# Bag rows summed by the gathering DMAs instead of by VectorE, in an embedding-bag recommendation kernel

**Trace summary.** One profiled execution on the slowest core, in us unless ns is written; L12 is line 12 of the kernel. 1 busy time (PEld: TensorE's weight loads), 2 busy tenths in 40 slices (PEclk: granted clock), 3 DMA queues, 4 the chain that ended last, 5 costly groups with the idle time before them and its releaser, 6 DMA issues.

```text
span 695.1 us, 15131 instructions; the slowest of 8 cores (692.5 to 695.1 us)
## 1 busy us (share of the span) xinstructions
PE 602.6 (87%) x5950; PEld 483.8 (70%) x5950; DVE 647.1 (93%) x450; ACT 653.8 (94%) x491; POOL 436.4 (63%) x213
## 2 busy tenths in 40 slices
PE   1888998889898889998988989999888899998986
PEld 1667767768677667676676776776766777766764
DVE  8899999999999999999999999999999999999922
ACT  3899999999999999999999999999999999999960
POOL 7888888888888888888888888588700000000000
PEclk9989999999999999999999999999999999999999
DMA  6272743544444346345445454364344334541600
GB/s 167 77 236 76 231 114 115 167 143 151 143 148 159 95 143 202 97 159 162 147 142 161 120 162 146 95 196 132 121 155 134 115 116 127 183 136 67 200 28 1
DMA packets 27735, 95.03 MB, mean 137 GB/s; under 512 B 6231, under 2 KB 8129, under 8 KB 27666
## 3 DMA queue, kind: packets, MB, share of 16 engines
q1 hardware_dynamic: 19410, 85.69, 38.2%
q0 software_dynamic: 6448, 6.67, 4.4%
q10 hardware_dynamic: 1808, 1.71, 0.9%
HBM read 94.04 MB, written 0.00 MB: 135 GB/s over the span
## 4 chain that ended last, share of the span: by engine, by line
DVE 47%; issue 22%; PE 18%; ACT 11%; DVEq 1%; DMA 1%; ACTq 0%
DVE hot_high L598 21%; DVE hot_low L598 11%; DVE planes L624 10%; ACT counts L554 8%; PE acc L408 7%; PE slots L386 5%; PE acc L412 3%; ACT planes L524 3%; DVE hot_low L617 2%; DVE bag_part L639 2%; PE hidden L453 2%; DVE high L582 1%; DVE low L588 1%; PE hidden L423 1%; DMA idx<-pair_idx 1%
## 5 line engine op out<-in xcount | busy, mean ns | idle before, releaser
L554 ACT ACTIVATE counts<-slots 128x1568 fp32r<-128x1568 uint8 x384 | 544.2, 1538 | 14.5 <-PE slots L386 13.2
L369 POOL DMA_INDIRECT rows_in<-tables,bag_idx_sb x200 | 427.2, 2136 | 61.8 <-issue 53.4
L408 PE MATMUL acc<-counts,planes 128*128 128x256 f32 x2016 | 314.0, 296 | 2.9 <-ACT feat_t L535 2.2
L386 PE MATMUL slots<-hot_low,hot_high 115*128 115x98 bf16 x3072 | 209.3, 210 | 83.6 <-ACT counts L554 60.4
L386 PEld LDWEIGHTS slots<-hot_low,hot_high 115*128 115x128 bf16 x3072 | 160.4, 99 | 170.0 <-issue 150.3
L408 PEld LDWEIGHTS acc<-counts,planes 128*128 128x128 f32 x2016 | 261.0, 191 | 5.2 <-issue 5.2
L598 DVE TENSOR_TENSOR hot_high<-iota,high 114x4096 bf16<-114x4096 uint16 x96 | 219.4, 2285 | 0.0
L598 DVE TENSOR_TENSOR hot_low<-iota,low 114x3136 bf16<-114x3136 uint16 x96 | 171.6, 1787 | 6.6 <-PE slots L386 5.2
L624 DVE TENSOR_TENSOR planes<-raw,planes 128x1792 fp32r<-128x1792 f32 x72 | 145.8, 2026 | 17.8 <-ACT planes L524 15.7
L524 ACT ACTIVATE planes<-raw 128x1792 fp32r<-128x1792 f32 x72 | 125.6, 1745 | 6.8 <-PE acc L408 6.8
L617 DVE TENSOR_SCALAR hot_low<-hot_low 50x3136 bf16<-50x3136 bf16 x96 | 93.7, 976 | 10.2
(11 more groups left out here) (32 smaller groups left out, 36.6 us busy)
## 6 DMA issues: line engine op xcount, KB each, us to landing
raw<-tables SPq DMA_DIRECT2D x72, 896.0 KB, 6.6
raw<-tables SPq DMA_DIRECT2D x24, 448.0 KB, 5.5
w<-ow_counted SPq DMA_DIRECT2D x24, 256.0 KB, 3.6
rows_in<-tables,bag_idx_sb POOLq DMA_INDIRECT x200, 4.9
idx<-pair_idx SPq DMA_DIRECT2D x12, 114.0 KB
raw<-dw_t ACTq DMA_DIRECT2D x1, 1024.0 KB, 8.3
w<-dense_t ACTq DMA_DIRECT2D x1, 512.0 KB, 4.8
w<-ow_gathered SPq DMA_DIRECT2D x4, 128.0 KB, 3.7
```

The source lines that it names most:

```text
L369: pool.indirect_dma_start(rows_in[:, m % GROUP_RING, j * D:(j + 1) * D], None, all_rows, bass.IndirectOffsetOnAxis(ap=bag_idx[:, n:n + 1], ...
L386: last = pe.matmul(slots[:, step % SLOTS, i * STRIDE:i * STRIDE + LOW], hot_high[0:K1, r % HOTS, pair // 2, :, pair % 2], hot_low[0:K1, r ...
L408: mm = pe.matmul(acc[:, 0:NB], planes[:, split % RING, first + r, :, :].rearrange("p s d -> p (s d)").bitcast(F32R), counted_row(t, a, r). ...
L554: act.activation(stored(t, k).bitcast(F32R).rearrange("p a r (i s) -> p a r i s", s=2), src, ACT.Copy) \
```

**Old kernel.**

| what | value |
|---|---|
| time, median of 3 runs | 696.29 us (695.52 to 700.03) |
| the profiled execution: span, slowest of 8 cores | 695.1 us (fastest core 692.5) |
| ScalarE busy | 653.8 us, 94% |
| VectorE busy | 647.1 us, 93% |
| TensorE (matmuls) busy | 602.6 us, 87% |
| GpSimd busy | 436.4 us, 63%, in the first 29 of 40 slices of the span |
| DMA | 95.03 MB, mean 137 GB/s |

**Computes.**

```python
# 26 tables of 12500 x 64 (f32); 2048 samples; each bag has 50 row numbers per table
dense_x = relu(relu(dense @ d_w1.T + d_b1) @ d_w2.T + d_b2)             # 2048 x 64
pooled = vmap(lambda tbl, idx: take(tbl, idx, axis=0).sum(axis=1))(emb_tables, sparse)
emb_x = transpose(pooled, (1, 0, 2)).reshape(2048, 26 * 64)
features = concatenate([dense_x, emb_x], axis=1)
y = relu(relu(features @ o_w1.T + o_b1) @ o_w2.T + o_b2)                # 2048 x 1
```

**Patch.** The ring `rows_in` and VectorE's adds are gone. `bag_part` now has four buffers of 5x64 columns: two for the even units and two for the odd ones. The first two groups of a unit are gathered into its two buffers as plain copies, the other eight with `compute_op=ALU.add`, so that the DMA adds the row to what the buffer holds. A group waits until the group before it in the same buffer has landed, and the first groups of units 2 and 3 until the unit two before has been turned. TensorE turns and sums 10 column blocks a unit instead of 5. The steps at which units are turned keep their numbers.

```diff
-GROUP_RING = 6
-ADDS = GROUPS - 1
+SETS = 2
+GROUP_ROUNDS = 2
...
 def unit_step(g):
-    return ROUND_CHUNKS * (add_round(ADDS * (g + 1) - 1) + 1)
+    return ROUND_CHUNKS * (GROUP_ROUNDS * GROUPS * (g + 1) + 1)
...
+def groups_before(m):
+    g, k = divmod(m, GROUPS)
+    return GROUPS // SETS * (g // 2) + k // SETS
+
+def set_of(m):
+    g, k = divmod(m, GROUPS)
+    return SETS * (g % 2) + k % SETS
...
-        rows_in = sb("rows_in", [P, GROUP_RING, GROUP * D], F32)
-        bag_part = sb("bag_part", [P, GROUP * D], F32)
+        bag_part = sb("bag_part", [P, 2 * SETS, GROUP * D], F32)
...
             for m in range(GATHERS * GROUPS):
-                if m >= GROUP_RING:
-                    g, k = divmod(m - GROUP_RING, GROUPS)
-                    pool.wait_ge(group_added, ADDS * g + max(k, 1))
+                g, k = divmod(m, GROUPS)
+                if k >= SETS:
+                    pool.wait_ge(set_landed[set_of(m)], 16 * GROUP * groups_before(m))
+                elif g >= 2:
+                    pool.wait_ge(gathered_summed, g - 1)
                 for n in range(m * GROUP, (m + 1) * GROUP):
                     j = n % GROUP
-                    pool.indirect_dma_start(rows_in[:, m % GROUP_RING, j * D:(j + 1) * D], None, all_rows,
-                                            bass.IndirectOffsetOnAxis(ap=bag_idx[:, n:n + 1], axis=0)) \
-                        .then_inc(group_landed[m % GROUP_RING], 16)
+                    pool.indirect_dma_start(bag_part[:, set_of(m), j * D:(j + 1) * D], None, all_rows,
+                                            bass.IndirectOffsetOnAxis(ap=bag_idx[:, n:n + 1], axis=0),
+                                            compute_op=ALU.bypass if k < SETS else ALU.add) \
+                        .then_inc(set_landed[set_of(m)], 16)
...
             def turn_gathered(g):
-                pe.wait_ge(group_added, ADDS * (g + 1))
+                for i in range(SETS):
+                    pe.wait_ge(set_landed[SETS * (g % 2) + i], 16 * GROUP * GROUPS // SETS * (g // 2 + 1))
                 if g > 0:
                     pe.wait_ge(gathered_copied, g)
-                for j in range(GROUP):
-                    mm = pe.matmul(gathered_bank, bag_part[:, j * D:(j + 1) * D], ident[:, :],
-                                   start=(j == 0), stop=(j == GROUP - 1))
+                for j in range(SETS * GROUP):
+                    i = SETS * (g % 2) + j // GROUP
+                    mm = pe.matmul(gathered_bank, bag_part[:, i, j % GROUP * D:(j % GROUP + 1) * D], ident[:, :],
+                                   start=(j == 0), stop=(j == SETS * GROUP - 1))
                 mm.then_inc(gathered_summed, 1)
...
-            def add_group(g, k):
-                m = GROUPS * g + k
-                if k == 1:
-                    dve.wait_ge(group_landed[(m - 1) % GROUP_RING], 16 * GROUP * ((m - 1) // GROUP_RING + 1))
-                    if g > 0:
-                        dve.wait_ge(gathered_summed, g)
-                else:
-                    dve.wait_ge(group_added, ADDS * g + k - 1)
-                dve.wait_ge(group_landed[m % GROUP_RING], 16 * GROUP * (m // GROUP_RING + 1))
-                before = rows_in[:, (m - 1) % GROUP_RING, :] if k == 1 else bag_part[:, :]
-                dve.tensor_tensor(bag_part[:, :], before, rows_in[:, m % GROUP_RING, :], ALU.add).then_inc(group_added, 1)
...
-                while adds < GATHERS * ADDS and add_round(adds) == r:
-                    add_group(adds // ADDS, adds % ADDS + 1)
-                    adds += 1
```

More of the change, by code:

```diff
@@ L128, in unit_step @@
 def unit_step(g):
-    return ROUND_CHUNKS * (add_round(ADDS * (g + 1) - 1) + 1)
-def add_round(n):
-    group = GROUPS * (n // ADDS) + n % ADDS + 1
-    return 2 * (group + 1)
+    return ROUND_CHUNKS * (GROUP_ROUNDS * GROUPS * (g + 1) + 1)
[5 more added lines that the diff above has]
+    return SETS * (g % 2) + k % SETS
 def schedule():
@@ L191, in build @@
         bag_idx = sb("bag_idx_sb", [P, GATHERS * BAG], I32)
-        rows_in = sb("rows_in", [P, GROUP_RING, GROUP * D], F32)
-        bag_part = sb("bag_part", [P, GROUP * D], F32)
-        base = bag_part[:, 0:GATHERS * BAG].bitcast(I32)
+        bag_part = sb("bag_part", [P, 2 * SETS, GROUP * D], F32)
+        base = bag_part[:, 0, 0:GATHERS * BAG].bitcast(I32)
         dense_out = sb("dense_out", [D + 1, NB], F32)
@@ L226, in build @@
         rows_ready = sem("rows_ready")
-        group_landed = [sem(f"group_landed{i}") for i in range(GROUP_RING)]
-        group_added = sem("group_added")
+        set_landed = [sem(f"set_landed{i}") for i in range(2 * SETS)]
         dense_loaded = sem("dense_loaded")
@@ L363, in _ @@
             for m in range(GATHERS * GROUPS):
-                if m >= GROUP_RING:
-                    g, k = divmod(m - GROUP_RING, GROUPS)
-                    pool.wait_ge(group_added, ADDS * g + max(k, 1))
+                g, k = divmod(m, GROUPS)
[3 more added lines that the diff above has]
+                    pool.wait_ge(gathered_summed, g - 1)
                 for n in range(m * GROUP, (m + 1) * GROUP):
                     j = n % GROUP
-                    pool.indirect_dma_start(rows_in[:, m % GROUP_RING, j * D:(j + 1) * D], None, all_rows,
-                                            bass.IndirectOffsetOnAxis(ap=bag_idx[:, n:n + 1], axis=0)) \
-                        .then_inc(group_landed[m % GROUP_RING], 16)
-            for i in range(GROUP_RING):
-                pool.wait_ge(group_landed[i], 16 * GROUP * len(range(i, GATHERS * GROUPS, GROUP_RING)))
+                    pool.indirect_dma_start(bag_part[:, set_of(m), j * D:(j + 1) * D], None, all_rows,
+                                            bass.IndirectOffsetOnAxis(ap=bag_idx[:, n:n + 1], axis=0),
+                                            compute_op=ALU.bypass if k < SETS else ALU.add) \
+                        .then_inc(set_landed[set_of(m)], 16)
+            for i in range(2 * SETS):
+                pool.wait_ge(set_landed[i], 16 * GROUP * GROUPS // SETS * len(range(i // SETS, GATHERS, 2)))
         @block.tensor
@@ L644, in _ @@
             dve.wait_ge(iota_ready, 1)
-            pieces, adds = 0, 0
+            pieces = 0
             for r in range(NS * ROUNDS):
```

**Outcome.** The changed kernel takes 693.7 us (median of 22 runs, 693.4 to 702.3); the kernel before takes 696.7 us (median of 22 runs).

The account below looks back on a forecast made before the run. VectorE and ScalarE were taken to bound the kernel, with the gain limited by ScalarE's idle. 4.5 us gained less 0.5 us at the turns: 696.3 - 4 = 692.3 us, range 687 to 704 us.

Parts of the forecast that it names:

- Two engines bound it: From 200 to 400 us VectorE is busy 97.6 to 97.9 of each 100 us, ScalarE 99.0 to 99.2.
- only until ScalarE has no idle left: Where the adds stood, 500 us: ScalarE's idle, about 0.9 us per 100, caps the gain at 4 to 5 us.
- VectorE's own term: 36 adds leave VectorE, 32 of 484 ns and 4 of 486 ns: 17.4 us in all.
- The turns: At four turns, 20 more TensorE matmuls of 273 ns, 5.5 us, mostly absorbed: 0.5 us lost.
- The gathers stay off the path: GpSimd's gathers, if they keep their pace, end some 65 us before the last turn at 572 us.
- reckoned as harmless: Each of 160 adding gathers may cost 0.4 us more before the last turn is late.
- strongest case for a slower kernel: Adding gathers cost 1.07 us more issue each, 171 us over 160; kernel near 802 us; slower by over 1%: 0.23.
- The wait between groups of one buffer: Passes at once: landing takes 4.6 us (7.8 at most), the other buffer's five issues 12 us.

Follow-up runs that it names:

- the square of four kernels: Changed kernel with 10-block turns: 693.7 us without, 699.2 with 36 spare VectorE adds; with 5-block turns: 692.2 without, 696.8 with them.

**Why the prediction was right, and where it was off.**

**What set the outcome.** The change took 36 adds, 17.4 us by their records, off VectorE, and the kernel gained 3.0 us (696.7 to 693.7). The main cause is that VectorE's freed time could be used only in part, because ScalarE was as full: from 200 to 500 us of the kernel before it was idle for 2.7 us of 300. When some 24 us of ScalarE's work were cut out of both kernels, the same change gained 8.6 us in place of 3.0 on the core in the middle (689.7 to 681.1, in place of 694.0 to 691.0), and 4.5 us in place of 3.0 on the slowest. With the adds taken out and TensorE's turns as short as before, the kernel took 692.2 us: 4.5 us gained of the 17.4. ScalarE was then idle for 1.15 us of the same 300, most of it just behind the turns. In the changed kernel VectorE waits for TensorE ahead of the one-hots, 14.6 us in place of 5.2, and TensorE waits for ScalarE ahead of the counting matmuls, 62.1 us (60.4 before). The longer turns of TensorE gave 1.5 us back. Putting spare adds of the same size back took the gain away whole (699.2 us against 693.7, and 696.8 against 692.2), so it came from VectorE's work and not from the waits.

**Two engines bound it: right, but "only until ScalarE has no idle left" was too hard a rule.** The prediction took ScalarE's idle, 0.9 us in each 100, as all that could be gained. It gave 4.5 us for the adds, and 4.5 us were measured (4.6 with the adds put back on spare tiles as the comparison). That the two agree so well is partly luck. Between the profiled executions of the kernel before and of the one with short turns and no adds (spans 695.1 and 690.6 us) ScalarE's idle fell by 2.2 us only, and the other 2.3 us came off its busy time (653.8 to 651.5 us), though its work was the same. Overlapping records let a busy time shrink so; the term didn't reckon with it. But cutting some 24 us of ScalarE's work made the kernel before 4.3 us faster too, and the changed kernel 5.9 us, so ScalarE was no wall before the change; relieving either engine helped. So the size of this term was right, but its reason, ScalarE as the wall, holds at most for the changed kernel.

**VectorE's own term, 17.4 us, was too large.** Durations of records overlap: an add of 0.48 us stood between starts 0.40 us apart (313.21 and 313.61 us of the trace before), and VectorE's busy time, in which overlaps count once, fell by 12.3 us (647.1 to 634.8) and not by 17.4; with the adds put back it was 647.1 us again. The sum was not built on it, but on ScalarE's idle.

**The turns: this term was mis-sized.** The prediction gave 0.5 us, for 5.5 us of additional matmuls that TensorE would mostly absorb. The 5.5 us were too many, as records overlap here too: each of the 20 matmuls has two records of 273 ns, and still a turn grew by only 1.10 us (1.30 to 2.40), 4.4 us in four. TensorE's busy time grew by 4.6 us (602.6 to 607.2). But of this smaller sum 1.5 us came through, three times what was reckoned: 692.2 us with short turns, 693.7 with long ones. With the adds back on VectorE it was 2.4 us, known to about 1 us. TensorE had room by its share of 88 to 89%, but not where the turn stands: there it works without a gap for 2.4 us, and the matmuls that fill the next counts start 0.6 us later. From 200 to 500 us ScalarE then waits 0.83 and 0.76 us for them behind the two turns, and 0.46 and 0.44 us behind short ones. So the sum was 4.5 - 1.5 = 3.0 us where 4.5 - 0.5 = 4.0 was forecast, 693.7 against 692.3 us, inside the range.

**The gathers stay off the path: right, with less slack than thought.** With plain gathers in the changed kernel the time was 693.8 us, the same. An adding gather did cost more: the last gather started at 514 to 530 us, against 484 to 487 us with plain ones. That is 27 to 46 us over 160 of them, 0.17 to 0.29 us each, where 0.4 us was reckoned as harmless. So it stayed ahead of the last turn, at 567 to 572 us. The prediction's strongest case for a slower kernel, that an adding gather costs half as much again to issue, did not happen. The wait between groups of one buffer did pass almost at once: GpSimd waited for landings 0.3 to 1.6 us in all, by core.

**The order of the gathers.** The Trainium skill's page "DMA: Bandwidth & Descriptors", in its section "Rules for kernel authors", says in substance that an accumulating DMA reads its destination and writes it later with nothing held in between, so that the earlier DMA's semaphore has to be waited for. That is why the groups of one buffer follow one another and two buffers alternate; no run here leaves the wait out, and the trace shows only its price, 1.6 us on the slowest core.

**What to carry to other kernels.**

Work taken off an engine is worth its time only as long as no other engine is equally full: read the stretch in which it stood, not the page's shares, and here 4.5 of 17.4 us came through where the second engine stood at 99 of 100 us. Work added to an engine with 11% of idle is not free: 4.6 us of TensorE work in four blocks cost 1.5 to 2.4 us. Whether it would cost less spread out, no run shows. And to know what a mixed change is made of, put its parts back one at a time on spare data: the square of four kernels separated a gain of 4.5 us from a loss of 1.5 us that their sum of 3.0 hid.

**What the runs showed of the hardware that was not expected.**

An adding gather moves the same bytes in many more packets. From the page, the DMA queues of before and then of after (packets, MB, share of 16 engines):

```profile
q0 software_dynamic: 6448, 6.67, 4.4%
```

```profile
q0 software_dynamic: 24368, 6.67, 9.8%
```

That is 17920 packets more for 160 adding gathers, 112 each, and more than twice the engines' time, yet the large loads landed no later (the 896 KB pieces took 5.4 us in the median, 6.6 before).

The adding gathers' pace depended on what else ran: the last one started at 503 to 508 us with VectorE's spare adds and long turns (699.2 us), at 509 to 513 us with spare adds and short turns (696.8 us), at 514 to 530 us in the changed kernel (693.7 us), at 523 to 531 us with short turns and no adds (692.2 us), and at 547 to 554 us with ScalarE's work cut (687.9 us): the faster the kernel, the later. Single ones took up to 3.7 us. The plain gathers of before hardly moved when ScalarE's work was cut (497 to 499 us, then 498 to 504), but they could also wait for VectorE's adds to free a buffer (7.5 us once, in the trace before), so the two cannot be compared cleanly. The cause was not isolated and stays open. The Trainium skill's page "SBUF — State Buffer", in its section "SBUF: two separate sides", describes one way in which this could come about: while VectorE runs an instruction in its 2-port mode it holds a port pair that GpSimd needs to write descriptors. No run here separates that from other causes.
